# Second graph attention of a nine-phase network: the first two transposed units ahead of the next scores; semaphore clears split between the table and the combine

### What does this kernel compute?

```python
def _L3_gnn_ref(node_state, adjacency, Wq, Wk, Wv, Wo, bo):
    q = split_heads(node_state @ Wq.T)
    k = split_heads(node_state @ Wk.T)
    v = split_heads(node_state @ Wv.T)
    scores = jnp.einsum('bhqd,bhkd->bhqk', q, k) / math.sqrt(HEAD_DIM)
    log_adj = jnp.log(adjacency + 1e-06)
    scores = scores + log_adj[:, None, :, :]
    attn = jax.nn.softmax(scores, axis=-1)
    out = jnp.einsum('bhqk,bhkd->bhqd', attn, v)
    out = out.transpose(0, 2, 1, 3).reshape(b, n, HIDDEN)
    return out @ Wo.T + bo
# in the network:
x = x + _L3_gnn_ref(_layernorm(x, axis=-1), adj, L3_gnn_Wq, L3_gnn_Wk, L3_gnn_Wv, L3_gnn_Wo, L3_gnn_bo)
```

### What was edited?

In `gnn3` TensorE transposes units 0 and 1 of the previous step ahead of the new scores (they followed them before). VectorE moves these two units ahead of the minima, and unit 2 behind them. ScalarE does the output copy ahead of the exponentials of units 2 and 3, and normalises rows in pairs in the steps 1 and 2, where it did one in each step. Semaphores of a phase are kept in two groups, the first 20 and the rest: the table clears the 20, and GpSimd clears the rest in the block of `moe_combine`.

```diff
@@ begin_phase
             def _(g):
+                c.clear_few(g)
                 c.clear_last(g)
@@ phase_moe
     moe_table(nc, c, name, m, w, r, nxt)
-    c.last.close()
+    c.last_few.close()
     moe_experts(nc, c, name, m, w, r)
     moe_combine(nc, c, name, m, w, r)
+    c.last.close()
@@ moe_table, TensorE
                 pe.matmul(B[0][:, 0:E], r.ones[:], r.used[:], start=True, stop=True).then_inc(count_ps, 1)
-                c.clear_last(pe)
+                c.clear_few(pe)
                 pe.wait_ge(spread_ready, 1)
@@ moe_combine
-            if name == "ffn0":
-                @block.gpsimd
-                def _(g):
+            @block.gpsimd
+            def _(g):
+                c.clear_last(g)
+                if name == "ffn0":
@@ phase_gnn3, VectorE
+                        quad_before(t, par, q, first, lambda *at: evac_T(*at, (0, 1)))
                         scores_low(t, q)
-                        quad_before(t, par, q, first, lambda *at: evac_T(*at, (0, 1, 2)))
+                        quad_before(t, par, q, first, lambda *at: evac_T(*at, (2,)))
@@ phase_gnn3, ScalarE
-                        exp(t, q, (2,))
                         if q >= 2:
                             evac_o(t, par, q - 2)
                         elif not first:
                             evac_o(t - 1, 1 - par, q + 2)
-                        exp(t, q, (3,))
+                        exp(t, q, (2, 3))
                         quad_before(t, par, q, first, evac_last)
                         if not (isinstance(t, int) and t >= TURNS - 2):
-                            row_tile(t + 2, q)
+                            for k in {1: (0, 1), 2: (2, 3)}.get(q, ()):
+                                row_tile(t + 2, k)
@@ phase_gnn3, TensorE
+                        quad_before(t, par, q, first, lambda *at: turn_T(*at, (0, 1)))
                         scores(t, par, q)
-                        quad_before(t, par, q, first, lambda *at: turn_T(*at, (0, 1)))
@@ program
+            def clear_few(eng, last=last_used):
+                for one in last[:FEW]:
+                    eng.sem_clear(one)
+
+            def clear_last(eng, last=last_used):
+                for one in last[FEW:]:
+                    eng.sem_clear(one)
```

More of the change, by code:

```diff
@@ L3346, in _ @@
                                 pattern=[[-1, P]], channel_multiplier=1).then_inc(ident_ready, 1)
-        last_phase, last_used = None, []
+        FEW, last_few, last_rest, last_used = 20, None, None, []
         for k, name in enumerate(order):
@@ L3356, in program, with sem @@
                 moe_state(nc, c, nxt, MOE[nxt], c.moe, c.moe_memory)
-            phase, used = ExitStack(), []
-            def sem(n, phase=phase, used=used):
-                used.append(phase.enter_context(nc.semaphore(n)))
+            few, rest, used = ExitStack(), ExitStack(), []
+            def sem(n, few=few, rest=rest, used=used):
+                used.append((few if len(used) < FEW else rest).enter_context(nc.semaphore(n)))
                 return used[-1]
[L3364 to L3367, removed]
+            def clear_few(eng, last=last_used):
[4 more added lines that the diff above has]
+                    eng.sem_clear(one)
+            c.sem, c.clear_few, c.clear_last, c.last_few, c.last, c.next = sem, clear_few, clear_last, last_few, last_rest, nxt
             begin_phase(nc, c, name, nxt)
             PHASES[name](nc, c)
-            last_phase, last_used = phase, used
+            last_few, last_rest, last_used = few, rest, used
             if name in MOE:
@@ L3377, in _ @@
                     g.sem_clear(one)
-        last_phase.close()
+        last_few.close()
+        last_rest.close()
         with nc.Block() as block:
```

### What did one profiled run look like?

The page is one execution under the profiler, slowest core; times in us unless marked ns, Lnnn a source line. Parts: engine busy times, 40 slices in busy tenths (PEclk is TensorE's granted clock), DMA queues, the critical chain, the costliest instruction groups (busy, mean ns, idle before and its releaser), DMA issues. The chain is left out here.

```text
span 3286.2 us, 68925 instructions
## 1 busy us (share of the span) xinstructions
PE 2618.7 (80%) x19386; PEld 2093.1 (64%) x19386; DVE 2240.9 (68%) x6615; ACT 1815.8 (55%) x5194; POOL 978.0 (30%) x944
## 2 busy tenths in 40 slices
PE   5899986992785942789999999688887788849993
PEld 4577766992675942657777677455554455549993
DVE  6777774666675666667777777477777688845555
ACT  2343333663673633655555555477775677726664
POOL 0233334663352433300000000123322144544442
PEclk9899997996786975889999999799999899969996
DMA  5111112334321223200000000111111000012225
GB/s 198 45 58 58 58 33 74 85 85 129 121 75 45 65 61 126 68 1 1 0 0 0 0 0 1 35 40 49 41 38 59 15 27 26 27 47 62 62 64 174
DMA packets 150995, 176.94 MB, mean 54 GB/s; under 512 B 20176, under 2 KB 126672, under 8 KB 150224
## 3 DMA queue, kind: packets, MB, share of 16 engines
q1 hardware_dynamic: 125136, 127.06, 13.0%
q0 software_dynamic: 21504, 44.74, 4.0%
q10 hardware_dynamic: 4224, 3.59, 0.4%
HBM read 124.25 MB, written 51.05 MB: 53 GB/s over the span
## 5 line engine op out<-in xcount | busy, mean ns | idle before, releaser
L1195 POOL DMA_INDIRECT y_rows<-ffn_e_rows_out,ffn_e_scatter_at x352 | 340.1, 966 | 392.2 <-DVE ffn_e_rows_out L1223 223.8
L1337 PE MATMUL bank<-ffn_e_xT,ffn_e_mine 128*128 128x128 f32 x3360 | 438.2, 277 | 2.2 <-ACT ffn_e_xT L1269 1.4
L1337 PEld LDWEIGHTS bank<-ffn_e_xT,ffn_e_mine 128*128 128x128 f32 x3360 | 408.9, 194 | 3.4 <-ACT ffn_e_xT L1269 2.2
L719 POOL DMA_INDIRECT sorted_rows<-ffn_rows,ffn_slot x320 | 315.7, 987 | 280.4 <-issue 268.1
L1271 ACT ACTIVATE ffn_e_mine<-constants 128x512 f32 (+1 forms) x352 | 250.2, 712 | 114.6 <-issue 65.5
L1243 DVE TENSOR_TENSOR ffn_e_hid<-ffn_e_act,bank 128x256 f32<-128x256 f32 (+1 forms) x280 | 136.0, 486 | 222.4 <-ACT ffn_e_act L1297 188.2
L1347 PE MATMUL bank<-ffn_e_mine,ffn_e_hid 128*128 128x128 f32 x1968 | 278.0, 276 | 2.1 <-DVE ffn_e_hid L1247 1.8
L2579 ACT ACTIVATE gnn_prob<-bank,gnn_low 128x256 f32<-128x256 f32 x512 | 212.0, 497 | 90.9 <-DVE gnn_low L2494 90.9
L1347 PEld LDWEIGHTS bank<-ffn_e_mine,ffn_e_hid 128*128 128x128 f32 x1968 | 247.5, 192 | 4.8 <-DVE ffn_e_hid L1247 4.3
L2494 DVE TENSOR_REDUCE gnn_low<-bank 128x2 f32<-128x512 f32 x256 | 158.9, 682 | 71.5 <-PE bank L2686 71.5
L1297 ACT ACTIVATE ffn_e_act<-bank 128x256 f32<-128x256 f32 (+1 forms) x280 | 120.6, 431 | 110.7 <-PE bank L1337 110.1
(11 more groups left out here) (509 smaller groups left out, 6682.2 us busy)
## 6 DMA issues: line engine op xcount, KB each, us to landing
g_adj<-in_adjT SPq DMA_DIRECT2D x48, 512.0 KB, 3.9
ffn_e_rows_in<-sorted_rows SPq DMA_DIRECT2D x346, 66.0 KB
ffn_c_y<-y_rows SPq DMA_DIRECT2D x80, 256.0 KB, 3.1
g_adj_rows<-in_adj SPq DMA_DIRECT2D x16, 512.0 KB, 4.3
gnn_adj<-in_adjT SPq DMA_DIRECT2D x16, 512.0 KB, 4.3
gnn_adj_rows<-in_adj SPq DMA_DIRECT2D x16, 512.0 KB, 5.3
constants<-in_ffn SPq DMA_DIRECT2D x1, 6281.0 KB, 22.2
y_rows<-ffn_e_rows_out,ffn_e_scatter_at POOLq DMA_INDIRECT x352, 2.2
```

The costliest lines, as they stand in the source:

```text
L719: eng.indirect_dma_start(c.sorted_rows, bass.IndirectOffsetOnAxis(r.slot[par][:, k, j:j + 1], 0), r.rows[par][:, j, :], None).then_inc(r.d ...
L1195: g.indirect_dma_start(c.y_rows, bass.IndirectOffsetOnAxis(scatter_at[par][:, k:k + 1], 0), rows_out[par][:, k, :], None).then_inc(scatter ...
L1337: ins = pe.matmul(chunk(part, ch), chunk(weights[:, i * HALF:(i + 1) * HALF], ch), x, start=True, stop=True)
```

### How long did it take before?

| what | value |
|---|---|
| time, median of 3 runs | 3285.34 us (3283.62 to 3285.45) |
| profiled execution: its own time / its span | 3288.0 / 3286.2 us |
| window 2130 to 2510 us, inside `gnn3` | 58 steps in 380 us; granted TensorE clock 1.00 |
| busy in that window | PE 334.95, DVE 296.14, ACT 287.73, POOL 117.38 us |
| a step with `evac_v`: scores start, last exponential ends, next scores start | 2335.43, 2341.16, 2342.69 us |
| a step with `evac_q`: the same | 2342.69, 2349.08, 2349.13 us |
| a step with `evac_k`: the same | 2349.13, 2354.86, 2355.10 us |
| DVE waiting for TensorE's second product of the table (L1101) | 18.0 us in the three tables |
| table of `ffn0`: spread done, L1037 starts, GpSimd's last dispatch ends | 510.85, 516.82, 515.12 us |

### What did the forecast say?

The prediction took gnn3's loop of scores, minima, exponentials and next scores, with single score banks, to set the step. It summed 3285 + 32 (longer loop) - 7 (tables) = 3310 us, range 3296 to 3322, slower.

### What happened to the run time?

New time over old: 1.0097, so slower.

| | before | changed |
|---|---|---|
| time, median | 3285.4 us | 3316.55 us |
| lowest to highest | 3283.1 to 3288.38 us | 3314.67 to 3322.55 us |
| ratio, 95% interval | | 1.0097 [1.0084, 1.011] |
| profiled execution: its own time / its span | 3288.0 / 3286.2 us | 3323.9 / 3322.1 us |

The change costs about 31 us by the medians. The profiled execution of the changed kernel lies 7 us above its median, so differences of a few us between the two traces outside the changed places mean nothing.

What follows compares the result with a forecast made beforehand.

Steps and rivals of the forecast that it cites:

- The direction and the loop: gnn3's step loop: gains ScalarE's copy, a signal and four transposes, 1.15 us; steps become 6.88 us, one 7.54 us.
- The +32 us for this phase: gnn3: a turn grows from 26.2 to 28.2 us, over 16 turns about +32 us.
- the prediction's two terms: Whole kernel: about +32 us for gnn3's longer loop and -7 us for the tables.
- TensorE and VectorE have slack, what the order saves them is worth nothing: gnn3: VectorE (20.4 us busy a turn) and TensorE (23.1) have slack in 28.2 us turns, so their savings bring nothing.
- The tables, -7 us: Tables: with 20 clears TensorE's product follows the spread at once; about 5 and 2 us saved, little in ffn1.
- The opposite case: gnn3: evac_last does not hold up unit 1, row wait goes 15 times (-16 us), plus tables' 7: 3262 us; no chance given.

### Why was the prediction right, and where its terms were off?

**Main cause.** The changed kernel is slower (3316.55 us against 3285.4) because it puts ScalarE's copy of unit 3 into the loop that sets the step of the second graph attention. Units 1 and 3 are transposed through one PSUM bank. ScalarE frees it, and its list has the copy behind the last exponentials of the step. While unit 1 was transposed after the scores, that lateness was hidden. With unit 1 ahead of the scores, TensorE, which works in order, holds the scores back until the copy is done and unit 1 is through. Last exponential to next scores rose from 0.24 us to 1.19 us in a plain step, and a turn of four steps from 26.08 to 28.36 us. Two runs show it from two sides: with the copy moved to VectorE and both units still ahead of the scores, a turn took 24.13 us and the kernel 3244.59 us; with the copy left on ScalarE and only unit 0, which does not use that bank, ahead of the scores, the kernel took 3249.57 us.

**The direction and the loop.** The prediction said that the loop gains the copy, a signal and four transposes, 1.15 us, and that plain steps become 6.88 us and the one with the query's evacuation 7.54 us. The trace has 1.19 us, 6.92 us and 7.59 us. This step held. Within the 1.19 us the copy ended 0.49 us past the last exponential (0.51 predicted), the transposes began 0.14 us behind the copy (0.05 predicted for the signal) and the scores 0.56 us behind the transposes' start (0.59 predicted). The Trainium skill, page "TensorE: Matmul & The Clock Gate", section "Step-by-step: what each phase is for", says that matmuls stay in program order and that only weight loads are pulled ahead; the trace agrees, as the scores' matmuls started only after unit 1's transposes in the steps read here, although their own exponentials had been done 1.19 us before.

**The +32 us for this phase was too small.** It measured +37.3 us (412.0 to 449.3 us). The prediction took a turn as growing from 26.2 to 28.2 us; it grew from 26.08 to 28.36 us, 2.28 us, and over the 63 steps between the first and the last minima that is 63/4 x 2.28 = 36 us. On top come two steps at a lower clock, 1.2 and 1.1 us longer than their like (below), while the first turn grew by only 0.95 us. The 37.3 us here less 5.7 us in the tables (below) make 31.6 us, near the 31 us by the medians, where the prediction's two terms made 25 us.

**"TensorE and VectorE have slack, what the order saves them is worth nothing".** It held in the changed kernel: TensorE's waits for VectorE's moves fell from 25.5 to 0.4 us with no gain in time, as TensorE waited 53.3 us for the copy instead. But the saving was masked, not absent. ScalarE's part alone, which takes the row tiles off the turn's border, made the kernel 0.5% faster (3269.94 us) with `gnn3` at 394.3 us. With the new order as well and the copy on VectorE `gnn3` took 381.7 us, with only unit 0 ahead of the scores 385.9 us. The new order with ScalarE's part left as before was not run, so how much each would cost or give by itself stays open.

**The tables, -7 us.** With the clears alone the kernel took 3278.28 us, 7 us less by the medians, 3 to 9 us by the interval: the sum fits. Its terms do not. The prediction saw 5 us in the table of `ffn0`, 2 us in that of `ffn3` and little in that of `ffn1`. In the trace of the changed kernel, from the table's first result to the first instruction of the expert stage, `ffn0` shrank by 3.1 us, `ffn3` by 0.2 us and `ffn1` by 2.4 us. In `ffn0` and `ffn3` VectorE no longer ends last, but the next stage then starts late. In `ffn3` it starts 2.8 us after GpSimd's last dispatch ended (2963.58 to 2966.41), where it had started 1.2 us after VectorE's last instruction (2933.48 to 2934.64). In `ffn0` it starts 3.6 us after GpSimd's last dispatch (515.89 to 519.45), where it had started 1.4 us after VectorE's last instruction (520.38 to 521.80); there the last of the transfers that write the padding was issued as late as the dispatch (515.97), so which of the two holds the stage is not shown. That tail was missing from the sum. In `ffn1` GpSimd's last dispatch ends well ahead of VectorE's last instruction (1021.42 against 1024.98 us), and the stage starts 1.2 us behind VectorE both before and after (1031.60 to 1032.75, 1024.98 to 1026.13); so all of what TensorE's product gained there, 2.4 us, is saved. The sum of 7 us came near because two terms too large and one left out nearly cancel, which is luck.

**The opposite case.** It was that the copy would not hold up unit 1, with 3262 us. No step read in the changed kernel showed that. When experiments removed the wait, the times were lower still, 3244.59 and 3249.57 us: the opposite case took only the row wait off a turn, 1.07 us, but a turn fell from 26.08 to 24.13 and 24.33 us, as the step that had taken 6.42 us now takes 6.01 and 6.26 us, and TensorE's waits for VectorE's moves fell from 21.2 us to 0.4 and 13.4 us (window 2130 to 2460 us).

### What carries over to other kernels?

Before work is moved ahead in an in-order list, ask which buffer it needs, who frees that, and what stands ahead of the freeing instruction in the list of its own engine: a late copy costs nothing as long as only work behind the critical instruction needs it, and joins the loop once work ahead of that instruction does. A reordering that is a loss as a whole can hold a gain: here one unit fewer ahead of the scores, or the copy on another engine, turned +31 us into about -36 and -41 us. The Trainium skill, page "TensorEngine Tiling (Array Packing)", section "PSUM Bottleneck", advises to evacuate PSUM with both ScalarE and VectorE; both did so in all the kernels here, so no run tests that advice by itself. What these runs show beside it is that the place of the copy counts: behind the last exponentials, with a transpose that needs its bank ahead of the scores, it cost 0.95 us a step.

### What the hardware did that was not expected

In the changed kernel two steps of `gnn3` took 8.80 and 8.69 us from one minimum to the next, where the like step takes 7.59 us. The windows view of TensorE in the trace after, on three steps around the first (columns: stretch, length, busy time and instructions, granted clock, DMA share, GB/s):

```profile
2177.90:2184.80 6.90, 5.80 (x61) 1.00 0.01 2
2184.80:2193.60 8.80, 7.08 (x55) 0.85 0.41 122
2193.60:2200.60 7.00, 6.24 (x56) 0.95 0.00 0
```

the like step of the next turn, in the same view:

```profile
2214.39:2221.98 7.59, 5.88 (x55) 1.00 0.33 103
```

and the scores at the end of the slow step, in the timeline:

```profile
2190.65 0.89 PE L2710 MATMUL bank<-ident,gnn_prob 128*128 128x128 f32 x4 [0.95 <-ACT gnn_probT L2592]
2191.47 2.09 PE L2691 MATMUL bank<-gnn_kT,gnn_qm 32*128 32x256 f32 x16
```

The scores took 2.09 us instead of 1.15 us: the clock had dropped from 2.4 to 1.2 GHz for a moment (granted clock 0.85 over the step), in a step in which TensorE had waited twice, 0.77 us for ScalarE's output copy and 0.95 us for the copy of unit 3. But these waits alone do not bring it: the like step from 2356.06 us has the same two, 0.77 and 0.95 us, and nine like steps between 2156 and 2450 us, each with 5.87 or 5.88 us busy in 7.59 us, kept the clock at 1.00. The Trainium skill, page "TensorE: Matmul & The Clock Gate", section "What's actually happening", says that the clock goes by how busy the engine has been recently; the trace agrees in so far as TensorE was busy 273.72 of 330 us (2130 to 2460 us) in the changed kernel at a mean clock of 0.99, and in the same window 292.03 us before, 312.46 us with the copy on VectorE and 309.96 us with one unit ahead, all three at 1.00. What singled out these two steps is not shown.
